# The first bias of an edge layer moved from a product under node tiles to ScalarE's Relu

### What does this kernel compute?

```python
m_in = jnp.concatenate([x[src], edge_attr], axis=-1)
h = jax.nn.relu(m_in @ W1 + b1)          # 192 -> 256
m = jax.nn.relu(h @ W2 + b2)             # 256 -> 128
agg = jax.ops.segment_sum(m, dst, num_segments=x.shape[0])
out = x + agg
# then layer norm, relu, @ Wu + bu, residual, layer norm
```

### What does the change do?

The columns of b1 leave the three-row bias tile and come as a [128, 2] tile of their own; the product with three rows of ones in `p_tiles` goes; `hidden` becomes two activations of 512 columns, each with its column of b1 as bias.

```diff
-        bias = sb("bias", [3, D + DH])
-        bias_b = sb("bias_b", [3, D + DH], BF16)
-
-        bias3 = sb("bias3", [3, D + DH], BF16)
+        bias = sb("bias", [3, D])
+        bias_b = sb("bias_b", [3, D], BF16)
+        b1_sb = sb("b1_sb", [P, 2])
+
+        bias3 = sb("bias3", [3, D], BF16)
...
+                sp.dma_start(b1_sb[:, :], b1.rearrange("(c p) -> p c", p=P)).then_inc(ld_w, 16)
...
                 act.wait_ge(c_m, after(g - 2))
-                act.activation(hid[j % 2][:, :, :].rearrange("p c e -> p (c e)"), banks(2, 2), ACT.Relu).then_inc(c_hid, 1)
+                for c in range(2):
+                    last = act.activation(hid[j % 2][:, c, :], banks(2 + c), ACT.Relu, bias=b1_sb[:, c:c + 1])
+                last.then_inc(c_hid, 1)
...
                     to = ps[:, 4 + i // 2, i % 2 * DH:(i % 2 + 1) * DH]
-                    pe.matmul(to, ones_b[0:3, :], bias3[:, D:], start=True, stop=False)
-                    last = pe.matmul(to, x1_t[b % 2][:, i * P:(i + 1) * P], W1a_sb[:, :], start=False, stop=True)
+                    last = pe.matmul(to, x1_t[b % 2][:, i * P:(i + 1) * P], W1a_sb[:, :], start=True, stop=True)
```

More of the change, by code:

```diff
@@ L501, in _ @@
                                    (b2_sb[:, :], b2.rearrange("(a f) -> a f", a=1).to_broadcast([P, D])),
-                                   (bias[:, 0:D], bu.rearrange("(a f) -> a f", a=1).to_broadcast([3, D])),
-                                   (bias[:, D:], b1.rearrange("(a f) -> a f", a=1).to_broadcast([3, DH]))):
+                                   (bias[:, :], bu.rearrange("(a f) -> a f", a=1).to_broadcast([3, D]))):
                 sp.dma_start(dst_ap, src_ap).then_inc(ld_w, 16)
             with nc.allow_non_contiguous_dma(reason="scale and bias columns, loaded once"):
+                sp.dma_start(b1_sb[:, :], b1.rearrange("(c p) -> p c", p=P)).then_inc(ld_w, 16)
                 sp.dma_start(gamma_sb[:, :], gamma.rearrange("(p a) -> p a", a=1)).then_inc(ld_w, 16)
@@ L1385, in bias_part @@
                 if q == 2:
-                    dve.tensor_copy(bias3_k[:, :, :], bias3[:, 0:D].unsqueeze(1).to_broadcast([3, K, D]))
+                    dve.tensor_copy(bias3_k[:, :, :], bias3[:, :].unsqueeze(1).to_broadcast([3, K, D]))
                     dve.drain()
```

### What does the profiler show before the change?

One profiled execution on the slowest core, in us unless ns is written; L12 is line 12 of the kernel. 1 busy time (PEld: TensorE's weight loads), 2 busy tenths in 40 slices (PEclk: granted clock), 3 DMA queues, 4 the chain that ended last, 5 costly groups with the idle time before them and its releaser, 6 DMA issues.

```text
span 2493.3 us, 61857 instructions
## 1 busy us (share of the span) xinstructions
PE 2139.9 (86%) x19011; PEld 1705.0 (68%) x19012; DVE 1458.0 (58%) x4475; ACT 1302.4 (52%) x2672; POOL 1541.4 (62%) x1589
## 2 busy tenths in 40 slices
PE   1889989889888998888979789888988898889976
PEld 1887867667666766666434578777877787778764
DVE  5677566566666666565257256555655565556543
ACT  2556555555555555455046355555555555456545
POOL 3767766666666676664100577777777777777720
PEclk9998697998999899998989799999999999999999
DMA  9777787878888788877764444444444444444411
GB/s 214 211 212 216 219 239 224 246 221 249 242 240 242 230 245 235 234 232 228 193 140 130 120 132 133 131 131 132 133 130 131 133 131 132 131 128 135 131 43 46
DMA packets 355540, 437.93 MB, mean 176 GB/s; under 512 B 68013, under 2 KB 316940, under 8 KB 355142
## 3 DMA queue, kind: packets, MB, share of 16 engines
q0 software_dynamic: 62992, 154.78, 23.7%
q1 hardware_dynamic: 182104, 180.36, 23.4%
q10 hardware_dynamic: 110046, 97.84, 13.9%
HBM read 277.56 MB, written 155.23 MB: 174 GB/s over the span
## 4 chain that ended last, share of the span: by engine, by line
DMA 30%; POOL 29%; PE 16%; issue 12%; SPq 7%; ACT 3%; DVE 2%; DVEq 1%; ACTq 0%; POOLq 0%
POOL rows L695 29%; DMA counts_d<-block_sb 27%; PE ps L1015 6%; PE ps L960 3%; SPq L523 2%; SPq L536 2%; PE ps L973 2%; PE ps L1090 1%; ACT block_sb L725 1%; DMA inv_d<-acc_h 1%; DMA counts_d<-zeros_b 1%; SPq L466 1%; ACT row L896 1%; PE ps L1187 0%; SPq L534 0%
## 5 line engine op out<-in xcount | busy, mean ns | idle before, releaser
L656 POOL DMA_INDIRECT x_sb<-in_x,src_i x783 | 768.3, 981 | 389.6 <-issue 197.8
L695 POOL DMA_INDIRECT rows<-p_d,src_i x784 | 757.5, 966 | 392.6 <-issue 236.4
L725 ACT ACTIVATE block_sb<-ps 117x348 f16<-117x348 f32 x1566 | 619.6, 460 | 528.2 <-DMA counts_d<-block_sb 262.2
L960 PEld LDWEIGHTS ps<-low_hot,x_sb 128*117 128x117 bf16 x4698 | 436.2, 156 | 279.5 <-ACT block_sb L725 147.6
L1015 PE MATMUL ps<-cnt,m_parts 128*128 128x512 f16 (+3 forms) x2301 | 588.7, 376 | 21.4 <-DMA cnt<-firsts_d 15.9
L960 PE MATMUL ps<-low_hot,x_sb 128*117 128x116 bf16 x4698 | 484.3, 243 | 140.2 <-ACT block_sb L725 126.2
L1144 PE MATMUL ps<-W_sb,hid 128*128 128x128 f32 x3136 | 392.7, 280 | 0.0
L1144 PEld LDWEIGHTS ps<-W_sb,hid 128*128 128x128 f32 x3136 | 377.3, 197 | 0.0
L1416 DVE TENSOR_TENSOR acc<-acc,ps 128x26 f32 x783 | 111.2, 182 | 429.0 <-PE ps L975 233.0
L1624 DVE TENSOR_TENSOR pre<-ps,rows 128x1024 f32<-128x1024 f32 x196 | 240.0, 1224 | 165.0 <-DMA rows<-p_d,src_i 90.3
L973 PE MATMUL ps<-hot,x_sb 128*128 128x13 f32 x1566 | 315.3, 276 | 8.2 <-DVE acc L1416 5.6
(11 more groups left out here) (158 smaller groups left out, 1855.0 us busy)
## 6 DMA issues: line engine op xcount, KB each, us to landing
counts_d<-block_sb SPq DMA_DIRECT2D x783, 146.8 KB
cnt<-counts_d ACTq DMA_DIRECT2D x180, 384.0 KB
ea<-in_edge_t SPq DMA_DIRECT2D x196, 128.0 KB, 3.0
rows<-p_d,src_i POOLq DMA_INDIRECT x784
x_sb<-in_x,src_i POOLq DMA_INDIRECT x783
firsts_d<-block_sb ACTq DMA_DIRECT2D x261, 36.7 KB
cnt<-counts_d SPq DMA_DIRECT2D x24, 384.0 KB
counts_d<-zeros_b SPq DMA_DIRECT2D x5, 1566.0 KB
```

What stands on the lines that cost most here:

```text
L656: pool.indirect_dma_start(rows_a[n % RA][:, k, :], None, x, bass.IndirectOffsetOnAxis(src_i[:, c:c + 1].bitcast(U32), 0))\
L695: pool.indirect_dma_start(rows[g % RING][:, c % K, :], None, p_d, bass.IndirectOffsetOnAxis(src_i[:, c:c + 1].bitcast(U32), 0))\
L725: act.activation(block_sb[n % RB][0:ZC, k, h * HALF:(h + 1) * HALF], ps[0:ZC, i % 3, 0:HALF], ACT.Copy)\
L960: last = pe.matmul(ps[0:ZC, i % 3, at:at + TW], z[n % RZ][:, k, c * ZC:(c + 1) * ZC], low_hot[n % RH][:, k, :], start=True, stop=True)
```

### How long did it take before?

| what | value |
|---|---|
| time, median of 3 | 2495.61 us (2492.91 to 2496.85) |
| the profiled execution, its own time | 2495.08 us |
| its span in the profile | 2493.3 us |
| mean granted TensorE clock | 0.927 of full |
| TensorE busy | 2139.9 us (86%) |
| ScalarE busy | 1302.4 us (52%) |
| VectorE busy | 1458.0 us (58%) |
| GpSimd busy | 1541.4 us (62%) |

### Did it help?

New time over old: 0.9914, so faster.

| what | before | after |
|---|---|---|
| median of all runs | 2496.85 us (2492.91 to 2505.01, 7 runs) | 2475.95 us (2469.62 to 2483.12, 7 runs) |
| profiled execution, own time | 2495.08 us | 2477.92 us |
| its span | 2493.3 us | 2476.1 us |
| mean granted clock | 0.927 | 0.919 |
| first gather of the edge stage | 1391.27 us | 1371.66 us |

The ratio is 0.9914, 95% interval 0.9897 to 0.9931: faster by 0.86%, about twice the forecast.

The account below looks back on a forecast made before the run. TensorE bounds the node stage, GpSimd's 784 gathers the edge stage. Removed products give 12.2 us, less 1 to 2 for waits, so some 11 off; Relu costs 0 to 1: 2484.5 us predicted, from 2478 to 2493.

Parts of the forecast that it names:

- What bounds the kernel there: TensorE sets the pace of node projection, 1270 to 1390 us; gathers start after its last rows, everything behind moves along.
- What a removed product gives: Node stage: each removed three-row product saves 0.21 us at full clock (32 of them), 0.32 at half (17), 12.2 us.
- What is given back: Node stage: TensorE already waits for VectorE's normed rows in a few blocks, which keeps back 1 to 2 us.
- The chain's share as a check: Node stage: the chain of waits puts 3.9% of its 260 us, 10.1 us, on the removed product's line.
- ScalarE's Relu: Edge stage: two 512-column Relus take 1.19 us against 1.02, 0.17 more per group; expected cost 0 to 1 us.
- The other side: Edge stage: longer ScalarE turn delays adds, all 196 groups grow 0.17 us, costing 33, ending at 2518 us; slower: chance 0.04.
- The half microsecond of slack: Edge stage: ScalarE has about half a microsecond to spare in each turn, against its longer turn delaying the adds.

### Why the change gained twice what was forecast

The main cause: for most of the time between 1270 and 1390 us TensorE sets the pace, and each of 49 node tiles held a product with three rows of weights between products with 128. Such a product cost 0.41 us at full clock, of which 0.11 are its own streaming and 0.30 the two changes of weight rows, 128 to three and back. With the product put back alone, ScalarE's new Relus kept, the kernel took 2499.06 us, a ratio of 0.9998 to the one before. With the same product made 128 rows high a block of four tiles took 8.24 us, against 9.42 with three rows and 7.79 with none, and the kernel 2484.27 us. With the four three-row products of a block put one behind the other, which leaves one change each way, the block took 8.52 us.

Point by point:

- **What bounds the kernel there.** The forecast said that TensorE sets the node stage, that the gathers start when its last rows are stored, and that all behind it moves along. The last two held: the first gather started 19.6 us earlier, and the gathers took 994.0 us in place of 994.9. The first held for most of the stage; for 14.6 us of it before and 19.9 after, the chain of waits runs over VectorE and ScalarE.
- **What a removed product gives: the step that failed.** The forecast took for it the distance from its start to the start of the product behind it, 0.21 us (0.32 at half clock), 12.2 us in all. That is half of its price. The other 0.20 us stand in the time of the product with W1a, which the trace has as two passes, 0.63 us before and 0.43 after: 0.10 between the first pass and the second, and 0.10 between the second and the next three-row product. The load of that product did not begin under the pass ahead of it; the load queue was idle for 0.33 us there. Measured, a tile takes 0.41 us less at full clock and 0.62 at half clock. With the clock as it was before, 32 tiles at full and 17 at half, that makes 32 x 0.41 + 17 x 0.62 = 23.7 us in place of 12.2. What should have been read is the period from tile to tile, 0.84 us, against what the rest takes when packed: two passes with W1a, 0.43.
- **What is given back.** The forecast kept back 1 to 2 us for waits on VectorE's normed rows. TensorE's waits for them grew by 4.2 us (3.2 to 7.4), since a faster TensorE reaches them sooner, and the part of the chain that runs over VectorE and ScalarE grew by 5.4. Against that, the last five tiles ran at full clock after and at half clock before, some 0.42 us more each, 2.1 us. 23.7 and 2.1 less 4.2 is 21.6 us; the stretch from the first block to the first gather shrank by 20.5. The last microsecond stays open, and whether the clock came back early because of the change or by chance was not tried.
- **The chain's share as a check.** The 10.1 us that the chain of waits put on the removed line seemed to confirm the sum. It was no second witness: this chain gives a product the time up to the next one's start (0.21 us to the three-row product, 0.63 to W1a's), so the 0.20 us lost between W1a's passes and behind them stand on W1a's line.
- **ScalarE's Relu.** The forecast gave it 0.17 us more per group and 0 to 1 us of the time. A 512-column Relu with a bias column took 684 ns, one without (the first part of the message, written as bf16) 597, and the pair 1.27 us against 1.02 for the whole one: 0.25 more, 48 us of busy time. With one whole Relu and no bias the kernel took 2479.04 us, a ratio of 0.9922 to the one before, against 0.9914 with two. GpSimd's four gathers of 0.966 + 0.30 us set the turn, and the time came out of ScalarE's wait for the message products. The mechanism was right, the term per group a little small. By the Trainium skill, page ScalarE: Activation LUTs, section What ACT_TABLE_LOAD costs, each per-partition pointer operand adds about 93 ns to an activation. The trace agrees, with 684 - 597 = 87 ns, of which the other output type may be a part.
- **The other side.** That a longer ScalarE turn would delay the adds and cost 33 us was rightly given little: GpSimd's waits for VectorE's add were 3.4 us in the whole edge stage, 2.1 before. The half microsecond of slack that the forecast gave ScalarE is not what the profile shows: from 1500 to 2140 us it was busy for 347.15 of 640 us, so it had some 2.3 us of a turn of 5.06 to spare.

The Trainium skill, page TensorEngine Tiling (Array Packing), section Tiling Modes, says under its key properties that a change of tiling mode drains TensorE, while a change of tile within a mode does not, and lists modes of 128, 64 and 32 rows. The runs agree as far as they go: a change between 3 and 128 rows in both directions cost 0.30 us, and behind the first of four three-row products in a row the others cost only their streaming, 0.11 us each. Whether weights of three rows count as one of the smaller modes, and whether a drain is what takes the time, no run here shows; the runs show the price, and that it goes with rows and with the number of changes.

### What carries over to other kernels?

A small product between large ones is priced by the period with it less the packed time of the rest, and not by its busy time or the distance to the next start; look at the load queue for an idle gap ahead of it. Where weights of few rows must stay, put them together, or pad them to 128 rows: padded, this product cost 0.11 us in place of 0.41. Work that is added to an engine with idle time in each turn (here 0.25 us, with 2.3 to spare) need not cost time as long as another engine sets the turn.

### What did the runs show of the hardware?

- A change from 128-row to 3-row weights and back cost 0.30 us at full clock, in three steps of 0.10: ahead of the three-row product, ahead of the first 128-row product behind it (0.21 us from start to start in place of 0.11), and between that one and the second (0.32 in place of 0.22). With four three-row products in a row and eight of 128 rows behind them, each step came once a block (0.21, 0.20 and 0.32 us from start to start).
- A change between bf16 and fp32 weights of 128 rows cost nothing that shows: a bf16 product of 256 columns between fp32 ones took 0.11 us, half of the 0.216 that each of the 24 products of 512 columns takes (5.18 / 24).
- Among those 24, three in a row have weights of 96 rows and three of 114; they run at the same 0.216 us from start to start. The edge stage has 64-row products ahead of 128-row transposes, and the load queue is idle there for 69.1 us in 195 groups of the profile after; whether that costs time was not tried.
- The granted clock was at the half level (1.2 GHz) from about 1346 to 1363 us after, and again from about 1370; before, from about 1359 to 1403. After, it fell inside a wait of 3.23 us for normed rows that ended at 1347.27; before, it fell about 1 us behind a wait of 1.59 us that ended at 1357.82.
